# One more unit of lag between the projections and the attention of a batch, in a pipelined attention and FP4 feed-forward kernel

**Profile.** The page is one execution under the profiler, slowest core; times in us unless marked ns, Lnnn a source line. Parts: engine busy times, 40 slices in busy tenths (PEclk is TensorE's granted clock), DMA queues, the critical chain, the costliest instruction groups (busy, mean ns, idle before and its releaser), DMA issues.

```text
span 1775.2 us, 30240 instructions
## 1 busy us (share of the span) xinstructions
PE 1600.1 (90%) x10402; PEld 783.0 (44%) x10402; DVE 1295.8 (73%) x2767; ACT 1327.6 (75%) x1758; POOL 922.6 (52%) x754
## 2 busy tenths in 40 slices
PE   4467878999999999999999999999999989999665
PEld 2212222444444444444454444454444444444554
DVE  3534443788788887888788886888788866666996
ACT  1267778888788887888788878888788878887221
POOL 5764446666656665666566565656566641111110
PEclk9989889999999999999999999999999999999997
DMA  3322212232222232222222222322122221111100
GB/s 84 61 55 52 51 48 61 61 67 67 61 57 61 55 68 61 59 60 57 64 67 61 58 58 58 67 64 61 42 68 67 64 58 37 38 37 40 37 30 12
DMA packets 237016, 99.22 MB, mean 56 GB/s; under 512 B 160576, under 2 KB 228032, under 8 KB 236864
## 3 DMA queue, kind: packets, MB, share of 16 engines
q1 hardware_dynamic: 236864, 97.30, 22.5%
HBM read 38.01 MB, written 25.69 MB: 36 GB/s over the span
## 4 chain that ended last, share of the span: by engine, by line
PE 79%; DVE 8%; ACT 6%; issue 5%; POOL 1%; DMA 0%; SPq 0%; DVEq 0%; POOLq 0%; ACTq 0%
PE bank L386 31%; PE pv L378 27%; PE scores L366 15%; ACT prob L540 4%; PE bank L453 3%; PE bank L392 3%; DVE h_v L683 1%; DVE h_am L675 1%; ACT h_e L588 1%; DVE h_v L686 1%; POOL rnorm L978 1%; ACT sq L555 0%; DVE h_ri L681 0%; DVE rot_s L736 0%; ACT qk L566 0%
## 5 line engine op out<-in xcount | busy, mean ns | idle before, releaser
L540 ACT ACTIVATE prob<-scores 128x1024 f32<-128x1024 f32 x1024 | 991.0, 1024 | 229.3 <-PE scores L366 221.2
L378 PE MATMUL pv<-prob,vst 128*32 128x512 f32 x4096 | 560.6, 620 | 1.1
L366 PE MATMUL scores<-qT,kT 64*128 64x512 f16 x2048 | 335.3, 391 | 68.8 <-ACT prob L540 37.9
L230 POOL TENSOR_TENSOR qk<-qkn,qk 128x512 f16<-128x512 f32 x114 | 169.3, 1505 | 369.1 <-ACT qk L566 369.1
L978 POOL TENSOR_TENSOR rnorm<-ssqc,mhalf 128x32 f32<-128x32 f32 x64 | 352.5, 5508 | 5.9 <-DVE qkn L753 0.6
L366 PEld LDWEIGHTS scores<-qT,kT 64*128 64x128 f16 x2048 | 66.6, 94 | 541.5 <-ACT prob L540 401.6
L386 PE MATMUL bank<-wgu_hi,xqT_hi 128*128 128x352 f32 x512 | 196.4, 384 | 26.6 <-DVE xqT_lo L808 20.4
L1002 POOL TENSOR_TENSOR ve<-mv,epsb 128x1 f32<-128x1 f32 x128 | 57.0, 445 | 298.3 <-DVE mv L786 153.6
L386 PE MATMUL bank<-wgu_lo,xqT_hi 128*128 128x352 f32 x512 | 170.4, 333 | 0.0
L386 PE MATMUL bank<-wgu_hi,xqT_lo 128*128 128x352 f32 x512 | 170.0, 332 | 0.0
L386 PE MATMUL bank<-wqkv_hi,xT_hi 128*128 128x512 f32 (+1 forms) x256 | 107.3, 419 | 55.4 <-DVE xT_lo L708 45.6
(11 more groups left out here) (84 smaller groups left out, 2775.6 us busy)
## 6 DMA issues: line engine op xcount, KB each, us to landing
attn_outT<-osb SPq DMA_DIRECT2D x64, 256.0 KB, 2.8
xT_s<-in_xT SPq DMA_DIRECT2D x64, 128.0 KB, 2.3
oraw<-attn_outT SPq DMA_DIRECT2D x128, 64.0 KB
osum<-inverse_sums SPq DMA_DIRECT2D x128, 64.0 KB
xb<-in_x SPq DMA_DIRECT2D x64, 128.0 KB, 2.1
out<-y SPq DMA_DIRECT2D x64, 128.0 KB, 1.8
h<-in_gate_up_w SPq DMA_DIRECT2D x11, 128.0 KB, 2.1
kT<-qk SPq DMA_TRANSPOSE x64, 3.3
```

Of the source, the lines that this page charges most:

```text
L230: eng.tensor_tensor(dst, qkn[:, heads, None, :].broadcast_to([P, H, 2, HD]), high_slots(t)[:, which, :, :, :], ALU.subtract).then_inc(S["l ...
L366: last = pe.matmul(scores[:, p, ab, :], kT[rows, k_pair + p, j * P:(j + 1) * P], qT[rows, q_pair + p, :], start=True, stop=True, tile_posi ...
L378: last = pe.matmul(pv[r:r + 2 * HD, :], vst[:, a % 2, j, hh, :], prob[:, j % 2, hh, :], start=j == 0, stop=j == KB - 1, tile_position=(0, r))
L540: act.activation(prob[:, j % 2, 2 * p:2 * p + 2, :], scores[:, p, :, :], ACT.Exp, scale=SM_SCALE).then_inc(S["act_exp"], 1)
```

**Old kernel.**

- median of three executions: 1776.56 us (1775.72 to 1776.77)
- the profiled execution: 1777.03 us, its span 1775.2 us
- mean granted TensorE clock: 0.967 of full speed
- TensorE busy: 1600.1 us, 90%
- ScalarE busy: 1327.6 us, 75%
- VectorE busy: 1295.8 us, 73%
- GpSimd busy: 922.6 us, 52%
- chain that ended last: TensorE 79%, VectorE 8%, ScalarE 6%, "issue" 5%, GpSimd 1%

**Task.**

```python
def attention(tokens, qkv_w, qkv_b, out_w, out_b):
    qkv = tokens @ qkv_w.T + qkv_b              # split into q, k, v of 16 heads
    q, k = rotate(q, sin, cos), rotate(k, sin, cos)
    q = q / max(norm(q), 1e-12); k = k / max(norm(k), 1e-12)
    attn = softmax(einsum('bhqd,bhkd->bhqk', q, k) * HD ** -0.5)
    out = einsum('bhqk,bhkd->bhqd', attn, v)
    return out @ out_w.T + out_b

def ffn(x, w_gate, w_up, w_down):               # I = 704
    # fp4_linear quantizes both operands to FP4 in blocks of 16 and multiplies
    h = silu(fp4_linear(x, w_gate)) * fp4_linear(x, w_up)
    return fp4_linear(h, w_down)

x = layernorm(x + attention(x, ...))
x = layernorm(x + ffn(x, ...))
```

**Patch.** The attention of a unit, and with it every stage whose lag is counted from `ATTN`, comes one step later behind the projections. `EARLY` grows by one as well, so nine steps instead of eight hold the projections alone, and the loop has one step more (`STEPS`, 85 instead of 84). No instruction of any stage and no buffer is changed.

```diff
@@ -48,7 +48,7 @@
     K_BASE = H * 4 * HD
     QK_SHIFT = K_BASE + HD
 
-    ATTN = KB + 1
+    ATTN = KB + 2
     C0 = ATTN + QT + 2
     C1, CQ, C2, C3, C4 = (C0 + k for k in (1, 2, 3, 4, 5))
     STEPS = UNITS + C4
```

**Predicted.** TensorE was taken to set the pace in the full steps. Holes closed, early step and moved projection summed to -31.5 + 5.2 - 2.1 = -28.4 us, so 1748 us, range 1742 to 1757.

**After the run.** Run time went down by 1.8%.

| | before | after |
|---|---|---|
| median | 1776.14 us (1775.22 to 1776.77, four executions) | 1744.50 us (1743.34 to 1744.70, four executions) |
| ratio of the times | | 0.982, 95% interval 0.980 to 0.984 |
| the profiled execution, its span | 1777.03 us, 1775.2 us | 1743.34 us, 1741.5 us |
| TensorE busy | 1600.1 us, 90% | 1588.3 us, 91% |

The kernel is 31.6 us faster. Thirteen executions of the kernel before, made beside the experiments, have a median of 1774.35 us; against them the gain is 29.9 us.

The account below looks back on a forecast made before the run.

Parts of the forecast that it names:

- The size of a hole: TensorE at seven inner batch starts: closing the waits gains 25.2 to 32.8 us, taken as 4.5 us each, 31.5 us.
- The price of the last hole: Step with the last batch start's wait: 28.49 us, claimed 4.68 us more than its neighbour.
- the upper bound: Most the seven inner batch-start waits could be worth: 7 x 4.68 = 32.8 us.
- The clock's part: Matmuls behind a batch-start wait run at a lower granted clock, so 4.5 us was taken for each.
- The early step: Ahead of the first scores: one more projections-only step, 9.98 us, less the first batch's 4.8 us wait: +5.2 us.
- The projection that leaves the steps with attention: One step with attention loses its projection and lasts 21.71 us instead of 23.81: -2.1 us.
- The buffers of keys: Every fourth tile's transposes wait for their own step's last scores; already issued after those, so no delay expected.
- the strongest case that the prediction made against itself: New transpose wait holds up the queue; late loads in 16 steps cost 37 us, giving 1785 us; slower had chance 0.04.

**Why the prediction was right, and where its sizes were off.**

The time was forecast at 1748 us and came out at 1744.5 us, against 1776.1 us before: 31.6 us saved where 28.4 were forecast.

**The main cause.** The attention of a batch began by waiting for the transposed keys of the batch's last tile, copied at the end of the step just before, although it reads those keys only in its eighth block. At seven batch starts TensorE, the busiest engine and with hardly another hole in its full steps, idled for 2.9 to 4.9 us, 25.2 us together. With one more unit of lag the keys land a step earlier, and all seven waits are gone. That the waits are the cause is shown from both sides: with the lag left at 9 and each key block waited for only where it is read, the kernel took 1735.1 us, 39 us less than the 1774.35 us measured beside it for the kernel before; and with the lag at 10 and such a wait put back at six batch starts it took 1772.2 us, within 0.2% of the same 1774.35 us. With lag 10 and each key block waited for only where it is read it took 1743.9 us, as the changed kernel does: there was no key wait left to gain from.

**The size of a hole: right in kind, too small.** The prediction knew that a hole costs more than its idle time, because of a lower clock behind it, and took 4.5 us for each hole, 31.5 us in all. Compared step by step with the kernel that has lag 9 and no holes, the seven were worth 4.2 to 6.4 us, 37.5 us together. The part beyond the idle time is a slower clock: behind every hole TensorE ran at a mean of 0.50 to 0.71 of full speed for about 5.5 us, and at 1.00 at a batch start without one. The Trainium skill describes this in "TensorE: Matmul & The Clock Gate", section "HAM oscillation — how this bites in real kernels": a wait for a DMA lets the clock fall, and the matmuls that follow pay for it. The trace agrees, with 22 to 27 instructions in 5.5 us where 44 run otherwise.

**One comparison was wrong.** The price of the last hole was read as 28.49 - 23.81 = 4.68 us, against the neighbouring step. That neighbour still held a projection and the step with the hole did not; a step like it without the hole takes 22.10 us, so the hole cost 6.39 us. The 4.68 us set the upper bound, just above the 4.5 us taken for all seven; and with the mean of 5.4 us the sum would have come to about 1742 us. The clock's part was named in the prediction, but no row was used to size it. So it is partly luck that 1748 us was only 3.5 us off: in the two profiled spans the holes gave 6.3 us more than forecast and the first output projection came 1.2 us less late, while 2.2 us in single steps, which the prediction did not have, went the other way; and the gain by the medians is 2 to 4 us smaller than by these two spans.

**The early step: right.** One more step of projections alone, 9.98 us, less the 4.8 us wait of the first batch that it covers, was forecast to put everything 5.2 us later; the first scores came 5.8 us later, 0.7 us of it from a later first projection, and the first output projection 4.0 us later. That last number belongs to this pair of executions: in the kernel with the six waits put back, which is the same up to there, the first output projection came at 283.06 us instead of 279.90. The projection that leaves the steps with attention gives back 2.1 us, as forecast (22.11 + 21.70 us after, 23.82 + 22.10 us with lag 9 and no holes). The price of the longer lag by itself, without holes on either side, was 8.8 us (1743.9 against 1735.1 us).

**The buffers of keys: right, no delay.** The transposes of every fourth tile now have a wait for the last scores of their own step; the prediction expected no delay, as they are issued after those scores anyway. Timelines of the kernel after, first the queue with the last tile of one batch and the first tile of the next, then the last scores of the step of the latter, and GpSimd, which writes the low halves of the keys and queries that are transposed:

```profile
449.72 1.28 SPq L340 DMA_TRANSPOSE kT<-qk  x1
...
473.53 1.28 SPq L340 DMA_TRANSPOSE kT<-qk  x1
```

```profile
470.98 0.61 PE L366 MATMUL scores<-qT,kT 64*128 64x512 f16 x4
```

```profile
470.52 2.94 POOL L230 TENSOR_TENSOR qk<-qkn,qk 128x512 f16<-128x512 f32 x2 [5.57 <-ACT qk L566]
```

The second transpose is the one with the new wait. It comes 23.81 us after the first, one ordinary step. The scores that it waits for end at 471.59, GpSimd at 473.46, and the transpose is issued at 473.53: GpSimd ends the wait. It is so at all thirteen tiles with the new wait (12, 16 and so on to 60): the transpose is issued 1.6 to 2.7 us behind the end of the scores and less than 0.1 us behind GpSimd. The view of the queue's own waits, kernel after, can mislead here:

```profile
SPq L177 <- POOL qk L230: 560.6, 56, 13.6
SPq L177 <- PE scores L366: 58.5, 6, 10.4
SPq L177 <- DVE qk L230: 55.2, 8, 8.6
```

The middle line is new, but it divides a wait that was there before: the three sum to 674.3 us, where the other two had 631.7 + 47.1 = 678.8 us before. So the strongest case that the prediction made against itself, a queue held up by this wait and late loads behind it in 16 steps, 1785 us, did not come about.

**What is left.** The account of the two profiled spans is +4.0 us at the first output projection, -31.4 us at the first six of the seven batch starts (4.50 + 4.52 + 6.36 + 5.19 + 6.34 + 4.49), -6.4 us at the last, -2.1 us for the projection, and +2.2 us in single steps (0.6 at the output projection of tile 3, 0.3 at tile 43, 1.3 behind tile 56): -33.7 us. The single steps were not looked into.

**What to carry to other kernels.**

In a software pipeline, wait for a transfer ahead of the first instruction that reads it, not ahead of the stage. Here that alone was worth 39 us. One more unit of lag, which moves the attention and everything behind it a whole step away from the projections, closed the same holes but gained only 31.6 us, since the extra early step costs 8.8 us. Look for waits that recur at a period of the data (a batch start), even where the view puts them down to "issue", and price one by the length of its step against a step of the same content, not by its idle time.

**What the runs showed of the hardware.**

- Equal idle times had unequal prices: after 2.87 and 2.88 us of idling TensorE's granted clock was 0.69 and 0.50 over the next 5.5 us, and the steps were 4.45 and 5.75 us longer.
- Kernels with such holes may vary more from one execution to the next; this is not shown. The kernel before took 1771.7 to 1776.7 us in thirteen executions and the one with six holes put back 1769.1 to 1775.3 in ten, but lag 9 without holes 1734.8 to 1735.4 us in four, the changed kernel 1743.3 to 1744.7 in four, and lag 10 with late key waits 1742.6 to 1744.9 in four. Four executions tend to spread less than ten or thirteen in any case, and an earlier four of the kernel before stayed within 1775.2 to 1776.8. That the clock behind the holes is the cause would fit the first point and was not tested.
